# Expert stage: gathered token tiles turned by VectorE in 32x32 blocks instead of by TensorE

## The chip, the cores and the metric

The kernel runs on one core of a Trainium2 chip. The metric is the device time of one launch in microseconds (us), the median of several runs. Engines are named as in the profile: PE (TensorE's matmuls), PEld (its weight loads), DVE (VectorE), ACT (ScalarE), POOL (GpSimd) and SP (the sync engine, which here only issues transfers).

## The reference

A decoder layer on x of shape 8 x 256 x 512 in float32: self attention with 16 heads, a retention block over a context, and a mixture of experts, each with a layer norm before it and a residual sum. What matters here is the last part:

```python
logits = h @ router_w.T                       # h: 2048 tokens x 512
probs = softmax(logits)
top_vals, top_idx = top_k(probs, 4)           # of 16 experts
comb = zeros((N, 16)).at[arange(N)[:, None], top_idx].add(top_vals / top_vals.sum(-1))
g = einsum('nh,ehi->eni', h, w_gate)          # i: 352
u = einsum('nh,ehi->eni', h, w_up)
y = einsum('eni,eih->enh', silu(g) * u, w_down)
routed = einsum('enh,ne->nh', y, comb)
shared = silu(h @ sh_gate) * (h @ sh_up) @ sh_down    # i: 1408
out = routed + sigmoid(h @ sh_gate_w) * shared
```

## The kernel before

Every matrix product is done as three products of float32 parts: a value is split into a high part, rounded to the matmul's format by ScalarE, and a low part, the difference, taken by VectorE. `matmul3` (lines 73 to 75) is the helper that issues the three.

The retention stage, which comes first, normalizes each tile of 128 tokens and, in `keep_row` (line 1383), keeps a copy of the normalized rows in SBUF, one token per partition and 512 features along it. GpSimd scatters these rows into a table in HBM, `slot_rows`, in which the tokens of each expert stand together in tiles of 256.

The expert stage, `experts`, runs 79 steps of one tile of 256 tokens each: 16 shared steps, 47 routed ones (the constant ROUTED; steps R0 to R1 - 1), 16 shared ones. In each step `widen` makes gate and up (`moe_gate`, `moe_up`) and `narrow` makes down for the tile of the step before (`moe_down`). The tile must have features on partitions, `hT`, in two buffers. A shared tile is loaded from HBM in that form, already split. A routed tile comes as rows, `x_rows`, 128 partitions of two tokens' rows each, and is turned one step ahead: `flip` (lines 1867 to 1877) makes eight 128x128 transposes on TensorE into two PSUM banks, after up and before down; `hT_high` on ScalarE (line 1952) and `hT_low` on VectorE (line 2014) then read the banks and write the high and the low part.

The order on each engine is that of the code; between engines there are semaphores alone. For step n and the tile n + 1 VectorE does: the low part of the products of step n - 1 (`act_low`, line 2030), the low part of down's weights (line 2007), of gate's weights, `products` (line 2024), `hT_low`, the low part of up's weights. ScalarE does the high parts of the same things, silu, and, last in a step, copies down's result (`results`, lines 1975 and 1976) to a buffer that SP stores. SP issues per routed step: the next tile of rows (line 1775, after `flipped`, that is when the tile before has been turned), gate's and up's weights and down's (line 1791, each after the low part of the former ones is done), and the store of results (line 1796). There is one buffer for rows and one for each kind of raw weights. After the last store GpSimd gathers the routed results and VectorE adds them, beside the second 16 shared steps.

Of the kernel before, what the change touches and what calls it, by code (L numbers as in the profile page):

```python
# [39 lines left out]
CLEARS = SLOTS // (P * ZERO_ROWS)  # L40
HI, LO = 0, 1


# [749 lines left out]
def retention(nc, x, stats, xT, o, ident, neg_half, ctxT, head_w, decayT, gate_w, out_w, gamma, beta, router, xt_dram,  # L793
# [11 lines left out]
    with Space(nc, "ret") as keep:  # L805
# [362 lines left out]
        with Space(nc, "mix") as s:  # L1168
# [195 lines left out]
            def _(act):  # L1364
# [16 lines left out]
                def keep_row(t, k):  # L1381
                    act.wait_ge(xn_ready, t + 1)
                    nc.scalar.activation(rows[:, bass.ds(t, 1), :].rearrange("p a e -> p (a e)"),
                                         xn[:, k, :], ACT.Copy).then_inc(row_kept, 1)

# [204 lines left out]
def experts(nc, x, rows, exp_logits, exp_gate, ident, xt_dram, slot_rows, slot_out, w_gate, w_up, w_down, out):  # L1590
# [17 lines left out]
    with Space(nc, "moe") as s:  # L1608
        x_rows = s.sb("x_rows", [P, 2, E])
        g_raw = s.sb("g_raw", [P, EC, WP])  # L1610
# [46 lines left out]
        down_bank = [s.bank(f"down{k}") for k in range(2)]  # L1657
        x_loaded = s.sem("x_loaded")
        g_loaded = s.sem("g_loaded")
# [46 lines left out]
        def fresh(before, this):  # L1706

            return this is not None and (this == ROUTE or this != before)

        def load_index(n, this):  # L1710
# [3 lines left out]
            return this if this < SHARED // 2 else this + ROUTED  # L1714

        def width(this):
            return WI if this == ROUTE else min(WP, WS - this * WP)
# [41 lines left out]
        def _(sp):  # L1759
            def load_x(n, this):  # L1760

                if this == ROUTE:
                    dst = x_rows[:, :, :]
                    src = slot_rows.rearrange("(s t p) e -> s p t e", t=2, p=P)[bass.ds(n - R0, 1), :, :, :].rearrange(
                        "s p t e -> (s p) t e")
                    if not isinstance(n, int) or n > R0:
                        sp.wait_ge(flipped, n - R0)
                else:
                    dst = hT_of(n, slice(0, 2)).bitcast(F32)
                    src = xt_dram[bass.ds(n - start(this), 1), :, :, :, :].rearrange("b p l c s -> (b p) (l c s)")  # L1770
                    if not isinstance(n, int) or n > 1:
                        sp.wait_ge(up_done, n - 1)
                if not isinstance(n, int) or n > 0:
                    sp.wait_ge(x_loaded, 16 * n)
                sp.dma_start(dst, src).then_inc(x_loaded, 16)

# [89 lines left out]
        def _(pe):  # L1866
            def flip(n):

                pe.wait_ge(x_loaded, 16 * n + 16)
                if not isinstance(n, int) or n > R0:  # L1870
                    pe.wait_ge(hT_ready, n - R0)
                for tile in range(2):
                    for c in range(EC):
                        bank, col = flip_bank[c // 2], (c % 2) * TS + tile * P
                        last = nc.tensor.transpose(bank[:, col:col + P], x_rows[:, tile, c * P:(c + 1) * P],  # L1875
                                                   ident[:, :])
                last.then_inc(flipped, 1)

            def widen(n, this, w, w_ready, banks, banks_read, done):

                if this == ROUTE:
                    pe.wait_ge(hT_ready, n - R0 + 1)
                else:
                    pe.wait_ge(x_loaded, 16 * n + 16)
                pe.wait_ge(w_ready, load_index(n, this) + 1)
# [34 lines left out]
            def step(n, phases, counting):  # L1920
                _, before, this, after = phases
                widen(n, this, g_w, g_ready, gate_bank, silu_ready, gate_done)
                widen(n, this, u_w, u_ready, up_bank, act_ready, up_done)
                if counting:
                    count_tokens()
                if after == ROUTE:
                    flip(n + 1)
                if before is not None:
                    narrow(n - 1, before)
# [5 lines left out]
        def _(act):  # L1935
# [13 lines left out]
            def hT_high(n):  # L1949
                act.wait_ge(flipped, n - R0 + 1)  # L1950
                for k in range(2):
                    last = nc.scalar.activation(hT_of(n, HI, slice(2 * k, 2 * k + 2)), flip_bank[k][:, :], ACT.Copy)
                last.then_inc(hT_hi, 1)

# [45 lines left out]
        def _(dve):  # L2000
            def weights_low(n, this, raw, w, hi, ready):
# [3 lines left out]
                else:  # L2005
                    part = slice(0, EC), slice(0, width(this))
                nc.vector.tensor_tensor(w[:, LO, part[0], part[1]], raw[:, part[0], part[1]],  # L2007
                                        w[:, HI, part[0], part[1]], ALU.subtract).then_inc(ready, 1)

            def hT_low(n):  # L2010
                dve.wait_ge(hT_hi, n - R0 + 1)
                for k in range(2):
                    chunks = slice(2 * k, 2 * k + 2)
                    last = nc.vector.tensor_tensor(hT_of(n, LO, chunks), flip_bank[k][:, :], hT_of(n, HI, chunks),
                                                   ALU.subtract)
                last.then_inc(hT_ready, 1)

# [123 lines left out]
            def step(n, phases, own):  # L2141
# [3 lines left out]
                if fresh(before2, before):  # L2145
                    weights_low(n - 1, before, d_raw, d_w, d_hi, d_ready)
                if fresh(this, after):
                    weights_low(n + 1, after, g_raw, g_w, g_hi, g_ready)
# [134 lines left out]
```

## Time and profile before

| | |
|---|---|
| median of 3 runs | 2445.45 us (2445.17 to 2451.28) |
| span of the profiled execution, first to last instruction (the only time that the profile has) | 2445.3 us |
| PE busy | 2294.9 us, 94% of the span |
| DVE busy | 1409.2 us, 58% |
| ACT busy | 1011.3 us, 41% |
| POOL busy | 459.4 us, 19% |
| mean granted clock of TensorE | 0.977 of full speed |
| mean rate of the transfers | 142 GB/s |

Busy shares are averages over stages that differ; the stage that the change touches lies between about 1604 and 2236 us of the span, and the one that writes the rows ends near 1400 us.

### The profile page before, as it was taken

What the parts mean: (1) busy time and instruction counts of PE and PEld (TensorE: products, weight loads), DVE (VectorE), ACT (ScalarE), POOL (GpSimd) and SP (SyncE); (2) the same over time, 40 slices, a digit from 0 to 9 for tenths busy, and PEclk for the clock granted to TensorE, in tenths of its full rate; (3) what the DMA queues carried; (4) which work ended last, traced back from release to release, by engine and by line L of the source; (5) the groups of instructions that cost most, each with busy time, mean ns of one, the idle gap of its engine ahead of it and who ended that gap; (6) DMA issues with size and microseconds to landing.
All of it is one profiled execution on the core that took longest, in us unless ns stands there. A gap on an engine that the chain in (4) does not pass through costs nothing. (4 is left out here: it accounts for less than half of the span.)

```text
span 2445.3 us, 41090 instructions
## 1 busy us (share of the span) xinstructions
PE 2294.9 (94%) x14032; PEld 2021.1 (83%) x14032; DVE 1409.2 (58%) x2484; ACT 1011.3 (41%) x2099; POOL 459.4 (19%) x445
## 2 busy tenths in 40 slices
PE   3899999999999999996869799999999999999997
PEld 2788878887888888884757599999999999999986
DVE  5555565556655665555667454256666666665455
ACT  2444444444444544443432212145555555554111
POOL 1222222222222222221024106400000000000343
PEclk9999999999999999996989899999999999999998
DMA  7322132223211300000134327558777777877565
GB/s 282 114 69 68 54 119 69 69 69 120 75 54 59 103 35 34 34 17 23 46 110 129 134 112 287 208 171 244 239 244 242 241 242 240 242 240 249 166 230 206
DMA packets 155218, 347.69 MB, mean 142 GB/s; under 512 B 9377, under 2 KB 92961, under 8 KB 142497
## 3 DMA queue, kind: packets, MB, share of 16 engines
q1 hardware_dynamic: 144928, 313.49, 40.0%
q0 software_dynamic: 10240, 33.56, 4.0%
q8 instruction: 29, 0.48, 0.1%
q14 instruction: 21, 0.16, 0.0%
HBM read 250.02 MB, written 87.56 MB: 138 GB/s over the span
## 5 line engine op out<-in xcount | busy, mean ns | idle before, releaser
L73 PE MATMUL attn_bank<-weights_w,weights_xt 128*128 128x512 f32 x768 | 311.2, 405 | 13.2 <-PEq L54 7.4
L75 PE MATMUL attn_bank<-weights_w,weights_xt 128*128 128x512 f32 x768 | 304.4, 396 | 0.0
L74 PE MATMUL attn_bank<-weights_w,weights_xt 128*128 128x512 f32 x768 | 303.8, 396 | 0.0
L771 POOL TENSOR_TENSOR attn_rms<-attn_sums,all_neg_half 128x4 f32<-128x4 f32 x128 | 132.4, 1035 | 767.7 <-DVE attn_sums L637 767.7
L73 PE MATMUL moe_gate<-moe_hT,moe_g_w 128*128 (+2 forms) x916 | 258.5, 282 | 10.3 <-DVE moe_g_w L2007 10.3
L74 PE MATMUL moe_gate<-moe_hT,moe_g_w 128*128 (+2 forms) x916 | 258.9, 283 | 0.0
L75 PE MATMUL moe_gate<-moe_hT,moe_g_w 128*128 (+2 forms) x916 | 258.8, 283 | 0.0
L75 PE MATMUL moe_up<-moe_hT,moe_u_w 128*128 (+2 forms) x916 | 258.8, 283 | 0.0
L74 PE MATMUL moe_up<-moe_hT,moe_u_w 128*128 (+2 forms) x916 | 258.2, 282 | 0.0
L73 PE MATMUL moe_up<-moe_hT,moe_u_w 128*128 (+2 forms) x916 | 258.0, 282 | 0.0
L555 ACT ACTIVATE attn_probs<-attn_bank,attn_neg_max 128x256 f32<-128x256 f32 x256 | 119.1, 470 | 292.7 <-DVE attn_neg_max L660 292.7
L1861 POOL DMA_INDIRECT moe_got<-slot_out,moe_slot x64 | 68.0, 1062 | 799.7 <-DMA slot_out<-moe_y 705.2
L637 DVE TENSOR_REDUCE attn_sums<-attn_squares 128x4 f32<-128x516 f32 x128 | 88.4, 690 | 201.9 <-ACT attn_squares L535 201.4
L73 PE MATMUL moe_down<-moe_d_w,moe_act_w 128*128 128x512 f32 (+1 forms) x458 | 186.5, 407 | 14.1 <-DVE moe_act_w L2030 11.4
L73 PEld LDWEIGHTS moe_gate<-moe_hT,moe_g_w 128*128 128x128 f32 (+1 forms) x916 | 170.3, 186 | 13.9 <-DMA moe_hT<-xt_scratch 10.4
L74 PE MATMUL moe_down<-moe_d_w,moe_act_w 128*128 128x512 f32 (+1 forms) x458 | 181.2, 396 | 0.0
L73 PEld LDWEIGHTS attn_bank<-weights_w,weights_xt 128*128 128x128 f32 x768 | 146.8, 191 | 41.5 <-issue 9.9
L75 PE MATMUL moe_down<-moe_d_w,moe_act_w 128*128 128x512 f32 (+1 forms) x458 | 180.3, 394 | 0.0
L75 PEld LDWEIGHTS attn_bank<-weights_w,weights_xt 128*128 128x128 f32 x768 | 146.0, 190 | 33.7
L74 PEld LDWEIGHTS moe_gate<-moe_hT,moe_g_w 128*128 128x128 f32 (+1 forms) x916 | 170.2, 186 | 3.1
L75 PEld LDWEIGHTS moe_gate<-moe_hT,moe_g_w 128*128 128x128 f32 (+1 forms) x916 | 170.2, 186 | 0.0
L73 PEld LDWEIGHTS moe_up<-moe_hT,moe_u_w 128*128 128x128 f32 (+1 forms) x916 | 169.8, 185 | 0.0
(269 smaller groups left out, 5558.5 us busy)
## 6 DMA issues: line engine op xcount, KB each, us to landing
moe_d_raw<-in_w_down SPq DMA_DIRECT2D x47, 768.0 KB, 5.3
moe_g_raw<-in_w_gate SPq DMA_DIRECT2D x47, 704.0 KB, 6.1
moe_u_raw<-in_w_up SPq DMA_DIRECT2D x47, 704.0 KB, 5.6
moe_hT<-xt_scratch SPq DMA_DIRECT2D x32, 1024.0 KB, 5.5
weights_xt<-xt_scratch SPq DMA_DIRECT2D x31, 1024.0 KB, 6.6
slot_rows<-attn_zeros SPq DMA_DIRECT2D x24, 1024.0 KB, 8.5
moe_x_rows<-slot_rows SPq DMA_DIRECT2D x47, 512.0 KB, 4.6
slot_out<-moe_y SPq DMA_DIRECT2D x47, 512.0 KB, 6.0
```

Of the source, the lines that this page charges most:

```text
L73: nc.tensor.matmul(out, a_hi, b_lo, start=start, stop=False)
L74: nc.tensor.matmul(out, a_lo, b_hi, start=False, stop=False)
L75: return nc.tensor.matmul(out, a_hi, b_hi, start=False, stop=stop)
L555: last = nc.scalar.activation(probs[:, u % 2, tile, :], score_bank[u % 2][:, tile * S:(tile + 1) * S], ACT.Exp, bias=neg_max[:, u, tile:ti ...
L637: nc.vector.reduce_sum(sums[:, n, :], squares[:, n % 2, :, :], AX_X).then_inc(summed, 1)
L771: nc.gpsimd.tensor_tensor(rms[:, n, :], sums[:, n, :], neg_half[:, 0:HG], ALU.pow).then_inc(rms_ready, 1)
L1861: nc.gpsimd.indirect_dma_start(out=got[:, t % 2, k, :], out_offset=None, in_=slot_out, in_offset=bass.IndirectOffsetOnAxis(ap=slot[:, t, k ...
```

## The change

The rows are kept in another order of features: the four quarters of each 128-feature chunk are sorted so that all features of partition quarter q stand together. A tile of 256 tokens is then loaded as `x_blocks`, where partition 32 q + t holds, for 8 tokens, the 128 features of quarter q. One VectorE instruction, `turn`, transposes all 32x32 blocks of it into `h_full` in SBUF, features on partitions; it writes one element in eight along a row, because a block's 32 tokens stand 8 apart. `hT_high` and `hT_low` read `h_full`, in one instruction each instead of two. `turn` for tile n + 1 stands in step n between the low parts of down's and of gate's weights, and it now signals `flipped`. `flip` and its place in TensorE's order are gone. Tiles of rows and shared tiles get a semaphore each.

```diff
 def keep_row(t, k):
     act.wait_ge(xn_ready, t + 1)
-    nc.scalar.activation(rows[:, bass.ds(t, 1), :].rearrange("p a e -> p (a e)"),
-                         xn[:, k, :], ACT.Copy).then_inc(row_kept, 1)
+    nc.scalar.activation(rows[:, bass.ds(t, 1), :].rearrange("p a (q c r) -> p c (a q) r", q=QUADS, c=EC),
+                         xn[:, k, :].rearrange("p (c q r) -> p c q r", c=EC, q=QUADS),
+                         ACT.Copy).then_inc(row_kept, 1)
...
-        x_rows = s.sb("x_rows", [P, 2, E])
+        x_blocks = s.sb("x_blocks", [P, TS // BLOCK, P])
+        h_full = s.sb("h_full", [P, EC, TS])
...
                 if this == ROUTE:
-                    dst = x_rows[:, :, :]
-                    src = slot_rows.rearrange("(s t p) e -> s p t e", t=2, p=P)[bass.ds(n - R0, 1), :, :, :].rearrange(
-                        "s p t e -> (s p) t e")
                     if not isinstance(n, int) or n > R0:
                         sp.wait_ge(flipped, n - R0)
+                    src = slot_rows.rearrange("(s t) (q k) -> s q t k", t=TS, q=QUADS)
+                    sp.dma_start(x_blocks[:, :, :],
+                                 src[bass.ds(n - R0, 1), :, :, :].rearrange("s q t k -> (s q) t k")).then_inc(
+                        blocks_loaded, 16)
...
-            def flip(n):
-
-                pe.wait_ge(x_loaded, 16 * n + 16)
-                if not isinstance(n, int) or n > R0:
-                    pe.wait_ge(hT_ready, n - R0)
-                for tile in range(2):
-                    for c in range(EC):
-                        bank, col = flip_bank[c // 2], (c % 2) * TS + tile * P
-                        last = nc.tensor.transpose(bank[:, col:col + P], x_rows[:, tile, c * P:(c + 1) * P],
-                                                   ident[:, :])
-                last.then_inc(flipped, 1)
...
-                if after == ROUTE:
-                    flip(n + 1)
                 if before is not None:
                     narrow(n - 1, before)
...
             def hT_high(n):
                 act.wait_ge(flipped, n - R0 + 1)
-                for k in range(2):
-                    last = nc.scalar.activation(hT_of(n, HI, slice(2 * k, 2 * k + 2)), flip_bank[k][:, :], ACT.Copy)
-                last.then_inc(hT_hi, 1)
+
+                act.wait_ge(up_done, n - 1)
+                nc.scalar.activation(hT_of(n, HI), h_full[:, :, :].rearrange("p c n -> p (c n)"), ACT.Copy).then_inc(
+                    hT_hi, 1)
...
+            def turn(n):
+
+                dve.wait_ge(blocks_loaded, 16 * (n - R0) + 16)
+                if not isinstance(n, int) or n > R0:
+                    dve.wait_ge(hT_ready, n - R0)
+                nc.vector.transpose(h_full[:, :, :].rearrange("p c (t b) -> p b c t", t=BLOCK),
+                                    x_blocks[:, :, :].rearrange("p b (c r) -> p b c r", r=BLOCK)).then_inc(flipped, 1)
+
             def hT_low(n):
                 dve.wait_ge(hT_hi, n - R0 + 1)
-                for k in range(2):
-                    chunks = slice(2 * k, 2 * k + 2)
-                    last = nc.vector.tensor_tensor(hT_of(n, LO, chunks), flip_bank[k][:, :], hT_of(n, HI, chunks),
-                                                   ALU.subtract)
-                last.then_inc(hT_ready, 1)
+                nc.vector.tensor_tensor(hT_of(n, LO), h_full[:, :, :].rearrange("p c n -> p (c n)"), hT_of(n, HI),
+                                        ALU.subtract).then_inc(hT_ready, 1)
...
                     weights_low(n - 1, before, d_raw, d_w, d_hi, d_ready)
+                if after == ROUTE:
+                    turn(n + 1)
                 if fresh(this, after):
                     weights_low(n + 1, after, g_raw, g_w, g_hi, g_ready)
```

VectorE in the loop over the routed steps, before, from the low part of down's weights to that of up's (`moe_d_w`, `moe_g_w` and `moe_u_w` are the split weights, `moe_act_full` the products, `moe_hT` the turned tile):

```order
L2007 TENSOR_TENSOR moe_d_w<-moe_d_raw,moe_d_w 128x1536
L2002 REGISTER_ALU
L2007 TENSOR_TENSOR moe_g_w<-moe_g_raw,moe_g_w 128x4x352
L2019 REGISTER_ALU
L2024 TENSOR_TENSOR moe_act_full<-moe_up,moe_silu 128x512
L2024 TENSOR_TENSOR moe_act_full<-moe_up,moe_silu 96x256
L2014 ISA
L2014 REGISTER_ALU
L2014 TENSOR_TENSOR moe_hT<-moe_flip,moe_hT 128x512
L2014 ISA
L2014 TENSOR_TENSOR moe_hT<-moe_flip,moe_hT 128x512
L2007 TENSOR_TENSOR moe_u_w<-moe_u_raw,moe_u_w 128x4x352
```

The same place with the change:

```order
L2003 TENSOR_TENSOR moe_d_w<-moe_d_raw,moe_d_w 128x1536
L2008 ISA
L2011 STREAM_TRANSPOSE moe_h_full<-moe_x_blocks 128x8x128
L1998 REGISTER_ALU
L2003 TENSOR_TENSOR moe_g_w<-moe_g_raw,moe_g_w 128x4x352
L2020 REGISTER_ALU
L2025 TENSOR_TENSOR moe_act_full<-moe_up,moe_silu 128x512
L2025 TENSOR_TENSOR moe_act_full<-moe_up,moe_silu 96x256
L2016 ISA
L2016 REGISTER_ALU
L2016 TENSOR_TENSOR moe_hT<-moe_h_full,moe_hT 128x1024
L2003 TENSOR_TENSOR moe_u_w<-moe_u_raw,moe_u_w 128x4x352
```

One instruction has come in, the block transpose, ahead of the low part of gate's weights, and the tile's low part is one instruction of 1024 elements.

TensorE in the same loop before, where up ends and down begins:

```order
L75 MATMUL moe_up<-moe_hT,moe_u_w 96x256
L1869 ISA
L1875 MATMUL moe_flip<-all_ident,moe_x_rows 128x128 x8
L1899 REGISTER_ALU
L1901 REGISTER_ALU
L73 MATMUL moe_down<-moe_d_w,moe_act_w 128x512
```

And with the change:

```order
L77 MATMUL moe_up<-moe_hT,moe_u_w 96x256
L1896 REGISTER_ALU
L1898 REGISTER_ALU
L75 MATMUL moe_down<-moe_d_w,moe_act_w 128x512
L76 MATMUL moe_down<-moe_d_w,moe_act_w 128x512
```

The eight transposes and the wait ahead of them are gone, and down follows up. SP's order of transfers has not moved; the tile's load is now of shape 128x8x128 instead of 128x2x512.

## Rows read from the trace of the kernel before

**Rows 1.** The page, its head.

```profile
span 2445.3 us, 41090 instructions
```

**Rows 2.** Windows, routed steps: us, busy us per engine (instructions), clock, DMA share, GB/s.

```profile
1604.00:2236.00 632.00, 632.00 (x4564) 595.82 (x4563) 385.87 (x423) 357.01 (x506) 0.00 (x0) 1.00 0.78 239
```

**Rows 3.** Chain that ended last, one turning of 47: start us, us, what.

```profile
2217.04 0.87 PE moe_flip L1875 x8
```

**Rows 4.** Timeline of PE, a routed step: start us, us, instruction.

```profile
1801.56 0.28 PE L73 MATMUL moe_gate<-moe_hT,moe_g_w 128*128 x1
...
1810.08 1.04 PE L1875 MATMUL moe_flip<-all_ident,moe_x_rows 128*128 128x128 f32 x8
1810.87 0.47 PE L73 MATMUL moe_down<-moe_d_w,moe_act_w 128*128 128x512 f32 x1
...
1815.12 0.28 PE L73 MATMUL moe_gate<-moe_hT,moe_g_w 128*128 x1
```

**Rows 5.** Timeline of PE, the last routed step.

```profile
2235.47 0.28 PE L73 MATMUL moe_gate<-moe_hT,moe_g_w 128*128 128x256 f32 x1
...
2243.99 0.40 PE L73 MATMUL moe_down<-moe_d_w,moe_act_w 128*128 128x512 f32 x1
...
2248.11 0.28 PE L73 MATMUL moe_gate<-moe_hT,moe_g_w 128*128 128x256 f32 x1
```

**Rows 6.** Timeline of DVE, the step of rows 4; idle time before in brackets.

```profile
1805.15 1.76 DVE L2007 TENSOR_TENSOR moe_d_w<-moe_d_raw,moe_d_w 128x1536 fp32r<-128x1536 f32 x1 [0.36 <-ACT moe_d_w L1944]
1808.17 1.62 DVE L2007 TENSOR_TENSOR moe_g_w<-moe_g_raw,moe_g_w 128x1408 fp32r<-128x1408 f32 x1 [1.26 <-ACT moe_g_w L1947]
1810.34 1.02 DVE L2024 TENSOR_TENSOR moe_act_full<-moe_up,moe_silu 128x512 f32<-128x512 f32 x2 [0.54 <-PE moe_up L75]
1812.67 1.29 DVE L2014 TENSOR_TENSOR moe_hT<-moe_flip,moe_hT 128x512 f32 x2 [1.32 <-ACT moe_hT L1952]
1813.88 1.61 DVE L2007 TENSOR_TENSOR moe_u_w<-moe_u_raw,moe_u_w 128x1408 fp32r<-128x1408 f32 x1
```

**Rows 7.** Timeline of ACT, the same step.

```profile
1806.77 1.37 ACT L1947 ACTIVATE moe_g_w<-moe_g_raw 128x1408 fp32r<-128x1408 f32 x1
1811.29 1.09 ACT L1952 ACTIVATE moe_hT<-moe_flip 128x512 f32 x2 [3.15 <-PE moe_flip L1875]
...
1815.40 0.60 ACT L1975 ACTIVATE moe_y<-moe_down 128x512 f32<-128x512 f32 x1 [1.76 <-PE moe_down L75]
```

**Rows 8.** DVE's groups by shape: count, busy us, mean ns, idle us before.

```profile
L2089 DVE TENSOR_REDUCE moe_member<-moe_onehot 128x256 bf16<-128x1024 f32 x1 | 1.9, 1948 | 0.0
...
L2007 DVE TENSOR_TENSOR moe_g_w<-moe_g_raw,moe_g_w 128x1024 fp32r<-128x1024 f32 x1 | 1.2, 1226 | 3.2 <-ACT moe_g_w L1947 3.2
...
L2121 DVE TENSOR_REDUCE moe_place_k<-moe_picked 128x64 f32<-128x1024 f32 x1 | 1.2, 1221 | 0.0
```

**Rows 9.** Timeline of SP's transfers, the same step: time of issue.

```profile
1807.70 0.41 SPq L1796 DMA_DIRECT2D slot_out<-moe_y  x1
1811.37 0.41 SPq L1775 DMA_DIRECT2D moe_x_rows<-slot_rows  x1
1812.04 0.59 SPq L1791 DMA_DIRECT2D moe_g_raw<-in_w_gate  x1
```

**Rows 10.** The page's DMA issues: count, KB each, median us to landing.

```profile
moe_x_rows<-slot_rows SPq DMA_DIRECT2D x47, 512.0 KB, 4.6
slot_out<-moe_y SPq DMA_DIRECT2D x47, 512.0 KB, 6.0
...
mix_xs<-second_xT SPq DMA_DIRECT2D x16, 512.0 KB, 3.6
```

**Rows 11.** Queues, 1271 to 1299 us, then two routed steps: packets, MB, share.

```profile
q1 hardware_dynamic: 4831, 2.43, 29.7%
...
q1 hardware_dynamic: 3477, 6.53, 78.9%
```

**Rows 12.** The kept rows' line: count, ns min/median/max, first and last start.

```profile
L1383 ACT ACTIVATE all_rows<-mix_xn x16: 612/623/627, 1296.1 to 1392.0; 128x512 f32 x12, 128x512 f32<-128x512 f32 x4
```

More of the change, by code:

```diff
@@ L41 @@
 HI, LO = 0, 1
+QUADS = 4
+BLOCK = P // QUADS
 class Space:
@@ L1657, in experts @@
         down_bank = [s.bank(f"down{k}") for k in range(2)]
-        x_loaded = s.sem("x_loaded")
+        blocks_loaded = s.sem("blocks_loaded")
+        hT_loaded = s.sem("hT_loaded")
         g_loaded = s.sem("g_loaded")
@@ L1714, in load_index, with shared_index @@
             return this if this < SHARED // 2 else this + ROUTED
+        def shared_index(n, this):
+            return n if this < SHARED // 2 else n - ROUTED
         def width(this):
@@ L1772, in load_x @@
                         sp.wait_ge(up_done, n - 1)
-                if not isinstance(n, int) or n > 0:
-                    sp.wait_ge(x_loaded, 16 * n)
-                sp.dma_start(dst, src).then_inc(x_loaded, 16)
+                    if not isinstance(n, int) or n > 0:
+                        sp.wait_ge(hT_loaded, 16 * shared_index(n, this))
+                    sp.dma_start(dst, src).then_inc(hT_loaded, 16)
             def expert(n, this):
@@ L1883, in widen @@
                 else:
-                    pe.wait_ge(x_loaded, 16 * n + 16)
+                    pe.wait_ge(hT_loaded, 16 * shared_index(n, this) + 16)
                 pe.wait_ge(w_ready, load_index(n, this) + 1)
```

## The prediction

> **What bounds the kernel now.** I read the span first [rows 1]: 2445.3 us in the profiled execution, 0.15 under the 2445.45 median of the runs shown, so its rows can be taken off that median directly. Then the windows by stage, because the change acts in one stage: from 1604 to 2236 us, the routed experts, TensorE is busy for 632.00 of 632.00 us at a granted clock of 1.00, VectorE for 385.87 (61%) and ScalarE for 357.01 (56%) [rows 2]. A stage in which one engine never rests is set by that engine's work, and the chain that ended last agrees: it runs through TensorE there, and each turning of a token tile stands on it with 0.87 us [rows 3]. There are 47 routed tiles, so 47 such pieces.
>
> TensorE's timeline of one step shows the parts [rows 4]: gate from 1801.56, then up, the eight transposes from 1810.08, down from 1810.87, the next gate at 1815.12. The period is 13.56 us. The last routed step turns nothing, as a shared tile comes next, and is otherwise the same work [rows 5]: gate at 2235.47, down at 2243.99, next gate at 2248.11, so 12.64 us. The difference is 0.92, more than the 0.87 of the chain: the transposes take 0.79 until down starts, and down itself takes 4.25 behind them against 4.12 behind up.
>
> **What is removed.** All 376 transposes, from the one engine that is never idle: 47 x 0.92 = 43.2 us. Bounds: 47 x 0.87 = 40.9 from the chain, 43.2 from the step that has none. I take 43.2, because that step is a measurement of the very sequence that remains.
>
> **What is added, and what hides it.** All times here count from a gate's start, 1801.56 in [rows 4].
>
> VectorE gets one block transpose T of 128x1024 elements, after its low part of the down weights, which ends at 1806.91, that is 5.35 [rows 6]. T has no row of its own. At least it could cost nothing; the nearest rows of 1024 elements from SBUF to SBUF take 1.22 to 1.23 us, and one whose reading steps over 64 bytes takes 1.95 [rows 8]. The transpose writes with a step of 32 bytes, so I take 1.95, the row it resembles most in its steps, and keep 0 and 3.9 (twice it, were a block first filled and then drained) as ends.
>
> By that, T ends at 7.30. The gate weights' low part, which had been waiting for ScalarE until 8.14 - 1.53 = 6.61 (1808.14 in [rows 7]), starts at 7.35 and ends at 8.97 (1.62); products waits for up (8.52 without the transposes, plus the 0.26 that stood between in [rows 4, 6]), so it starts at 9.0 and ends at 10.05 (1.02); ScalarE's rounding of the turned tile needs only T, no longer up and the transposes, and is done by about 8.4 (1.09 in [rows 7], with as many elements); the low part of the tile follows products at once and takes 1.23 [rows 8], to 11.3. The next gate wants it at 12.64. That leaves 1.3 us. Up's weights follow (1.61), to 13.0, and are wanted at 12.64 + 4.26. So the 0.92 is not given back to a wait as long as T is under 12.64 - 5.35 - (1.62 + 1.02 + 1.23 + 0.2 for handovers) = 3.2 us. Price beyond: the next step's start on VectorE is released by the end of down and not by the gate, so the chain closes over two steps, 2p = 12.64 + 9.4 + T, and half of the excess is paid per step. The gain is gone where p is 13.56, at T near 5.1; VectorE's own sum (385.87 x 13.56 / 632 = 8.3 a step, plus T) reaches 13.56 at 5.3.
>
> Two statements of the Trainium skill speak against the change. The first is about the store: that reduction which steps over 64 bytes took 1948 ns where one of as many elements in order took 1221 [rows 8]. The Trainium skill, SBUF — State Buffer, section Door 1: The DMA port swizzle, says that accesses run at full rate only while they stay in one 16-byte line and pay for each new line; the two rows agree for reading, and no row here shows it for writing. By the row the sum loses nothing; a T over 3.2 us would be needed, and by the rule, if a new line on every write cost several cycles, case (c) below is what would come of it. The second is VectorE: DVE Perf Modes, section Rules for kernel authors, in the Trainium skill, which advises TensorE for a 128x128 transpose whose result may lie in PSUM, as it may here. The rows say that this path costs 0.92 of the busiest engine a step; by the rule the old form would stay the better, which is the no-gain case below. That page's table in The three transpose paths has 311 ns for 128x128 in bf16 on VectorE; eight of those would be 2.5 us (an estimate), and the sum by it is the same, as it is under 3.2.
>
> The load of a tile on the sync queue is now 1024 pieces of 512 bytes instead of 256 of 2 KB. In a window with nothing but 512-byte pieces, 2.43 MB take 29.7% of 28 us of the 16 engines [rows 11], so 512 KB take 1.79 us of them; at the mean of the routed steps (6.53 MB in 78.9% of 27.12 us, 10.70 us a step) they took 1.72 [rows 11]. Those pieces come from SBUF, these from HBM, so the bounds are +0.07 and four times today's, +5.2 (each piece as dear as a row now). I take 0.1 to 0.4: 11 us in a step of 12.64. The load is issued when the tile before is turned, at 6.7 to 7.3 of a step instead of 9.8 (1811.37 in [rows 9]), and is wanted 11 us later; it landed in 4.6 [rows 10], and the 512-byte load of the same size in 3.6 [rows 10]. The gate weights, queued behind it on SP, leave at 9.0 instead of 10.5 (1812.04 in [rows 9]); they too are only earlier.
>
> The tile's row is written by ScalarE in 16 runs of 32 elements, 16 times, 0.62 us each now [rows 12], in a stage where only the last two would delay the end; I allow +0.2 us, at most 1.2.
>
> **Sum.** 2445.45 - 43.2 + 0.2 = 2402.4 us.
>
> **Rivals.**
> (a) *Crowded queue, part of the gain.* The result store leaves at 6.1 (1807.70), lands in 6.0 at the median [rows 9, 10], and must land before ScalarE's next copy into the same tile, at 13.84 now (1815.40 in [rows 7]) and 12.9 then. The tile load and the gate weights now start right behind it. If it landed in 9 us, that copy, and after it T, would come 2.2 late; 1.3 of that is slack, half of the rest is paid: 0.45 a step, 21 us, so 2424. For it: the engines go from 79% to about 87%. Against it: the store is ahead in the queue, and it has 0.8 to spare before it delays anything. A T of 3.9 belongs here too: p = 11.0 + 1.95 = 12.97, 15.5 us given back, 2418.
> (b) *The pieces make the DMA engines the bound, slower.* The place is the tile load. From +1.94 us a step the 16 engines need more than 12.64; from +2.86 more than 13.56, and the kernel is slower than before. With pieces as dear as rows, 10.70 + 5.2 = 15.9 a step, 47 x 2.34 = +110: 2555. Against it: the 1.79 above. For it: no bulk read of 512-byte pieces from HBM has a row.
> (c) *VectorE becomes the bound, slower.* If the 32-byte step and four passes over an element came together, T = 7.8 and a step is 8.3 + 7.8 = 16.1: 2564. It decides from T near 5.1, 5 ns an element; the dearest row here is 1.9.
> (d) *No gain.* The transposes were cover for something else, and the next gate starts no earlier. Against it: the step without them in [rows 5], where every other wait of a routed step is present and TensorE went on at 12.64. 2445.
>
> **Chances.** Forecast 0.80, (a) 0.09, (b) 0.04, (c) 0.04, (d) 0.03. Faster: 0.80 + 0.09 = 0.89; same 0.03; slower 0.08. About 0.3%, 7 us, is what a measurement of this kernel tells from no change, and the gain of the likeliest case is six times that. Its own range is 2398 to 2410: the two bounds of the removal, 2402 and 2404.6, the rows' 1.2, and some us of the final gather, in which the runs of before differ by up to 6 (2445.17 to 2451.28). The given range, 2396 to 2425, takes in (a) and leaves out (b) to (d), with 0.11.
>
> **What would show it.** Right: routed steps of about 12.64 in TensorE's timeline, without idle time before gate or down; a block transpose between 1.2 and 2 us right behind the down weights' low part; the low part of the tile done 1 us or more before gate; tile loads landing within 5 us at a DMA share under 0.9. Wrong: TensorE waiting before gate for the low part of the tile (T too long), or VectorE waiting for the tile load (pieces too dear), or ScalarE's copy of results waiting for the store.

## The result and the profile after

The changed kernel takes 2507.23 us (median of 4 runs, 2505.77 to 2508.68) against 2447.26 us for the kernel before on the same chip (4 runs, 2445.17 to 2451.28): a ratio of 1.0249 with an interval of 1.0233 to 1.0265. It is 60 us slower. Forecast was 2402.4, with 0.08 for slower.

The page's head and its chain that ended last, against [rows 1, 3]; the two chain lines are shares of the span by engine and by line.

```profile
span 2506.9 us, 40204 instructions
...
DMA 24%; PE 14%; DVE 4%; POOL 1%; issue 1%; ACT 0%; SPq 0%; POOLq 0%; DVEq 0%; ACTq 0%
DMA moe_x_blocks<-slot_rows 22%; DVE moe_h_full L2011 4%; PE moe_gate L75 2%; DMA moe_got<-slot_out,moe_slot 2%; PE moe_gate L76 2%; PE moe_gate L77 2%; PE moe_up L77 2%; PE moe_up L76 2%; PE moe_up L75 2%; PE moe_down L75 1%; PE moe_down L76 1%; PE moe_down L77 1%; POOL moe_got L1870 1%; DVE all_x L2050 0%; DMA moe_g_raw<-in_sh_gate 0%
```

The chain no longer runs through TensorE in the routed steps: 22% of the span is one transfer, the tile's load. The windows view shows the same stretch as [rows 2] (busy us per engine with instructions, then the granted clock, DMA share and GB/s).

```profile
1604.00:2236.00 632.00, 568.90 (x3802) 525.52 (x3802) 429.92 (x383) 327.11 (x420) 0.00 (x0) 0.95 0.68 216
```

TensorE now rests for 63 of 632 us, and the DMA engines are not full either: 0.68, less than the 0.78 before. A transfer is the bound while the 16 engines rest a third of the time. The chain in order of time, around one step (start us, us, what), says how it closes on itself.

```profile
1801.25 2.20 DVE moe_h_full L2011
...
1803.62 12.77 DMA moe_x_blocks<-slot_rows
1816.39 0.02 issue
1816.41 2.22 DVE moe_h_full L2011
```

There is one buffer for the tile's blocks. So the load is issued when the tile before is turned, takes 12.77 us until it lands, and then VectorE turns it: 12.77 + 2.20 + 0.19 for handing over = 15.16 us from turn to turn, against a step of 13.56 before [rows 4]. Over all 47 turns the spacing is (2286.3 - 1594.9) / 46 = 15.03 us in the mean, by the line's row (count, ns min/median/max, first and last start in us):

```profile
L2011 DVE STREAM_TRANSPOSE moe_h_full<-moe_x_blocks x47: 2118/2196/2242, 1594.9 to 2286.3; 128x1024 f32<-128x1024 f32 x47
```

VectorE's timeline of the changed kernel shows the wait for the load in brackets (start us, us, instruction):

```profile
1805.74 1.01 DVE L2025 TENSOR_TENSOR moe_act_full<-moe_up,moe_silu 128x512 f32<-128x512 f32 x2
1806.67 1.21 DVE L2016 TENSOR_TENSOR moe_hT<-moe_h_full,moe_hT 128x1024 f32 x1
...
1816.41 2.21 DVE L2011 STREAM_TRANSPOSE moe_h_full<-moe_x_blocks 128x1024 f32<-128x1024 f32 x1 [2.02 <-DMA moe_x_blocks<-slot_rows]
```

TensorE's timeline of the same step shows the wait that follows from it, gate for the low part of the tile:

```profile
1808.28 0.38 PE L75 MATMUL moe_gate<-moe_hT,moe_g_w 128*128 x1 [2.03 <-DVE moe_hT L2016]
```

Why 12.77 us for a load that took 4.6 as rows [rows 10]? The windows of 2 us show what moves while it is under way:

```profile
1803.60:1805.60 2.00, 2.00 (x10) 1.66 (x9) 1.40 (x1) 1.51 (x2) 0.00 (x0) 1.00 0.94 360
1805.60:1807.60 2.00, 0.65 (x3) 0.19 (x1) 2.00 (x4) 1.38 (x1) 0.00 (x0) 1.00 0.37 124
1807.60:1809.60 2.00, 1.32 (x8) 1.33 (x9) 1.82 (x2) 0.27 (x1) 0.00 (x0) 0.83 0.27 80
1809.60:1811.60 2.00, 2.00 (x12) 2.00 (x11) 0.34 (x1) 2.00 (x5) 0.00 (x0) 0.50 0.29 80
1811.60:1813.60 2.00, 2.00 (x16) 2.00 (x16) 1.65 (x3) 1.00 (x1) 0.00 (x0) 0.82 0.45 91
```

For some 7 us the share stands at 0.27 to 0.37 and the rate at 80 GB/s, where windows around it have 0.94 and 360: about 0.27 x 16 = 4.3 engines' worth of work. The rest of the 12.77 us passes at both ends, beside older transfers (0.94 in the first window) and beside the weights that follow (0.45 and rising in the last). SP's timeline (start, us, transfer) shows that the queue is held up meanwhile; against [rows 9], the issue of gate's weights takes 6.22 us instead of 0.59:

```profile
1803.62 0.65 SPq L1774 DMA_DIRECT2D moe_x_blocks<-slot_rows  x1
1806.00 6.22 SPq L1800 DMA_DIRECT2D moe_g_raw<-in_w_gate  x1
1812.33 0.64 SPq L1800 DMA_DIRECT2D moe_u_raw<-in_w_up  x1
```

And what stands in that queue lands late; here is the median us from issue to landing, of the page; for the store it was 6.0 before [rows 10]:

```profile
moe_g_raw<-in_w_gate SPq DMA_DIRECT2D x47, 704.0 KB, 12.0
...
slot_out<-moe_y SPq DMA_DIRECT2D x47, 512.0 KB, 9.2
```

The theory that the experiments test: **few engines**. The load's source is written with the four feature quarters as its outermost part (`"s q t k -> (s q) t k"`), and the transfer is dealt to four of the 16 DMA engines. Those four carry 256 pieces each; the other twelve have nothing, because the next transfers wait behind it. Rivals: **dear pieces** (512-byte pieces from HBM are slow each, the prediction's (b)), and **sync queue** (what costs is that SP can't issue what stands behind the load).

### The profile page after: what moved, and what is told of

Same layout as the page of the kernel before. It is cut to its first block and busy times, and to the rows that moved or that the text cites. A ratio compares the mean times of both kernels' runs of the same rounds, so it can differ in the third digit from the quotient of the medians.

```text
span 2506.9 us, 40204 instructions
## 1 busy us (share of the span) xinstructions
PE 2284.2 (91%) x13656; PEld 2000.1 (80%) x13656; DVE 1499.7 (60%) x2484; ACT 1015.0 (40%) x2052; POOL 459.4 (18%) x445
## 5 line engine op out<-in xcount | busy, mean ns | idle before, releaser
L75 PE MATMUL moe_gate<-moe_hT,moe_g_w 128*128 (+2 forms) x916 | 276.2, 302 | 79.3 <-DVE moe_hT L2016 69.0
L76 PE MATMUL moe_gate<-moe_hT,moe_g_w 128*128 (+2 forms) x916 | 272.5, 297 | 0.0
L77 PE MATMUL moe_gate<-moe_hT,moe_g_w 128*128 (+2 forms) x916 | 271.9, 297 | 0.0
L75 PEld LDWEIGHTS moe_gate<-moe_hT,moe_g_w 128*128 128x128 f32 (+1 forms) x916 | 184.3, 201 | 98.0 <-issue 83.5
L76 PEld LDWEIGHTS moe_gate<-moe_hT,moe_g_w 128*128 128x128 f32 (+1 forms) x916 | 184.2, 201 | 1.4
L77 PEld LDWEIGHTS moe_gate<-moe_hT,moe_g_w 128*128 128x128 f32 (+1 forms) x916 | 184.0, 201 | 0.0
L75 PEld LDWEIGHTS attn_bank<-weights_w,weights_xt 128*128 128x128 f32 x768 | 145.8, 190 | 41.4 <-issue 9.9
```

Of the source, the lines that this page charges most:

```text
L75: nc.tensor.matmul(out, a_hi, b_lo, start=start, stop=False)
L76: nc.tensor.matmul(out, a_lo, b_hi, start=False, stop=False)
L77: return nc.tensor.matmul(out, a_hi, b_hi, start=False, stop=stop)
```

## The experiments

Ratios are to the kernel before on the same chip, with their intervals.

| run | us | ratio |
|---|---|---|
| four loads | 2406.08 | 0.983 (0.9814 to 0.9846) |
| two loads | 2797.0 | 1.143 (1.1399 to 1.1461) |
| before, on four | 2494.3 | 1.0198 (1.0172 to 1.0224) |
| scalar queue | 2663.41 | 1.0884 (1.0842 to 1.0925) |
| eight engines meant, joined | 2403.66 | 0.9839 (0.9813 to 0.9865) |
| wide pieces | 2400.58 | 0.9832 (0.9806 to 0.9859) |
| wide pieces, scalar queue | 2401.66 | 0.9828 (0.9802 to 0.9855) |
| turned twice | 2427.5 | 0.9938 (0.9916 to 0.9959) |
| one load, spread | 2400.63 | 0.9813 (0.9791 to 0.9835) |
| eight engines, apart | 2402.13 | 0.9815 (0.9785 to 0.9845) |

### Four loads

```diff
-                    sp.dma_start(x_blocks[:, :, :],
-                                 src[bass.ds(n - R0, 1), :, :, :].rearrange("s q t k -> (s q) t k")).then_inc(
-                        blocks_loaded, 16)
+                    for q in range(QUADS):
+                        sp.dma_start(x_blocks[q * BLOCK:(q + 1) * BLOCK, :, :],
+                                     src[bass.ds(n - R0, 1), q, :, :].rearrange("s t k -> (s t) k")).then_inc(
+                            blocks_loaded, 16)
...
-                dve.wait_ge(blocks_loaded, 16 * (n - R0) + 16)
+                dve.wait_ge(blocks_loaded, 64 * (n - R0) + 64)
```

> The changed kernel, but the tile's load is four transfers, one for each feature quarter (32 rows of partitions each), with the same 1024 pieces of 512 bytes. Theory, few engines: the load as one transfer, whose source has the four quarters as its outermost part, moves on about four of the 16 DMA engines (DMA share 0.27 to 0.37 from 1805.6 to about 1813 us), and that is why steps are 15.2 us. Four transfers whose outermost part is 32 should use all 16: share over 0.7 while they move, the wait for the tile load gone, steps of 12.64 to 12.8 us, 2402 to 2412 us, a ratio to the kernel before of 0.982 to 0.987. Rival, dear pieces: 512-byte pieces from HBM are slow each; their number and size are unchanged here, so about 2507 us. Rival, sync queue: what stands behind the load on SP is held up by issuing it; there are now four issues in place of one, so 2507 us or more.

It took 2406.08 us, 101 us less than the changed kernel and 41 less than before: a version that beats both. The wait for the tile is gone; VectorE's turns follow each other by 12.64 us and come at once behind down's weights:

```profile
1802.73 1.76 DVE L2004 TENSOR_TENSOR moe_d_w<-moe_d_raw,moe_d_w 128x1536 fp32r<-128x1536 f32 x1 [0.36 <-ACT moe_d_w L1940]
1804.41 2.16 DVE L2012 STREAM_TRANSPOSE moe_h_full<-moe_x_blocks 128x1024 f32<-128x1024 f32 x1
...
1817.05 2.17 DVE L2012 STREAM_TRANSPOSE moe_h_full<-moe_x_blocks 128x1024 f32<-128x1024 f32 x1
```

In the windows, TensorE has no idle time again:

```profile
1604.00:2220.00 616.00, 616.00 (x4383) 579.70 (x4382) 473.71 (x437) 374.28 (x478) 0.00 (x0) 1.00 0.85 256
```

The pieces are as many and as long as in the changed kernel, and SP has three more issues, so dear pieces and a queue held up by issuing both fall.

### Two loads

```diff
...
+                    for h in range(2):
+                        sp.dma_start(x_blocks[h * 2 * BLOCK:(h + 1) * 2 * BLOCK, :, :],
+                                     src[bass.ds(n - R0, 1), 2 * h:2 * h + 2, :, :].rearrange(
+                                         "s q t k -> (s q) t k")).then_inc(blocks_loaded, 16)
...
```

> The changed kernel, but the tile's load is two transfers of two feature quarters each, pieces of 512 bytes as before. Few engines: a transfer whose outermost part is 2 should use two engines, and if both take the same two, these carry 512 pieces each: of the 0.69 x 16 x 15.2 = 168 engine-us in a step of the changed kernel the load has about 24, so 12 us on each of two engines on top of the 9.0 us of everything else, 21 us a step, about 2780 us. If the two transfers take different pairs, about 2507. Dear pieces and sync queue: about 2507, or a little less, as two transfers run side by side.

2797.0 us, or (2797.0 - 2447.5) / 47 + 13.56 = 21.0 us a step, which is what few engines gave if both transfers take the same two. One of its windows while the loads move has a share of 0.14, near 2 / 16 = 0.125, at 44 GB/s, about half the rate of four engines:

```profile
1820.00:1822.00 2.00, 2.00 (x20) 2.00 (x19) 0.00 (x0) 0.00 (x0) 0.00 (x0) 1.00 0.14 44
```

### The kernel before, on four engines

```diff
-                    src = slot_rows.rearrange("(s t p) e -> s p t e", t=2, p=P)[bass.ds(n - R0, 1), :, :, :].rearrange(
-                        "s p t e -> (s p) t e")
+                    dst = x_rows[:, :, :].rearrange("p t e -> p (t e)")
+                    src = slot_rows.rearrange("(s b a t) e -> s a b (t e)", t=2, a=4, b=P // 4)[
+                        bass.ds(n - R0, 1), :, :, :].rearrange("s a b k -> (s a) b k")
```

> The kernel before, with its tile's row load written with an outermost part of four, in 128 pieces of 4 KB; the tokens of a tile land in another order, so the routed results go to other tokens of the same expert tile. Nothing is turned by VectorE here. Few engines: the load's 1.72 x 16 = 27.5 engine-us fall on four engines, 6.9 us each beside the 9.0 of the rest, 15.9 a step against 13.56: 2490 to 2555 us, ratio 1.02 to 1.045, with a DMA share near 0.3 while the load moves. Dear pieces: pieces are longer than before, so no change, 2445 us. Sync queue: 128 pieces take no longer to issue than 256, no change, 2445 us.

2494.3 us, a ratio of 1.0198: the way of dealing alone, with pieces of 4 KB and no turn on VectorE, makes the kernel before slower. It is at the low end of the expectation: (2494.3 - 2447.5) / 47 + 13.56 = 14.56 us a step, where the sum of work on four engines gave 15.9, so that sum is too high by over a microsecond here. SP is not held up here: behind this load, with 128 / 4 = 32 pieces for each engine, it issues gate's weights in 0.58 us, and the kernel is slower all the same. SP's timeline:

```profile
1812.67 0.58 SPq L1792 DMA_DIRECT2D moe_g_raw<-in_w_gate  x1
```

What waits is another thing than in the changed kernel: the gate weights, queued behind the load, land in 11.3 us (6.1 in the kernel before). The row of the page's issues:

```profile
moe_g_raw<-in_w_gate SPq DMA_DIRECT2D x47, 704.0 KB, 11.3
```

And VectorE's timeline, where their low part is held up for 5.46 us:

```profile
1810.87 1.63 DVE L2008 TENSOR_TENSOR moe_g_w<-moe_g_raw,moe_g_w 128x1408 fp32r<-128x1408 f32 x1 [5.46 <-ACT moe_g_w L1948]
```

### The load on ScalarE's queue

```diff
...
             def hT_high(n, more):
                 act.wait_ge(flipped, n - R0 + 1)
+                if more:
+                    load_blocks(act, n + 1)
...
```

`load_blocks` is the changed kernel's transfer, word for word.

> The changed kernel, but the tile's load (still one transfer with four quarters outermost) is issued from ScalarE's queue, right behind its wait for the turned tile, and nothing stands behind it on SP. Few engines: four engines still carry 6 us of it beside 9.0 of the rest, so steps stay at 15.0 us or more, 2495 to 2520 us. Sync queue: the gate weights no longer wait 6.2 us to be issued, so steps go to 12.64 to 13.6 us, 2402 to 2450. Dear pieces: about 2507, as long as the load itself is what VectorE waits for.

2663.41 us: slower than any of the three allowed for. The sync queue theory falls, as gate's weights are now issued in 0.58 us and the kernel lost 156 us more. Few engines gave a lower bound that holds, and a range that misses by 143 us. The trace shows where: the load is issued at 1811.28 and its tile is turned at 1829.15, 17.9 us later, with VectorE idle for 9.86 of them. ScalarE's timeline:

```profile
1811.28 0.55 ACTq L1768 DMA_DIRECT2D moe_x_blocks<-slot_rows  x1
```

VectorE's timeline:

```profile
1829.15 2.02 DVE L2014 STREAM_TRANSPOSE moe_h_full<-moe_x_blocks 128x1024 f32<-128x1024 f32 x1 [9.86 <-DMA moe_x_blocks<-slot_rows]
```

The trace tells the two queues apart, SP's as q1 and ScalarE's, which has the load alone, as q10 (packets, MB, share of the 16 engines). The first row is of 1813 to 1815 us, when the load moves alone, the second of 1818 to 1826, when SP's transfers move beside it, and the last two are of 1826 to 1828:

```profile
q10 hardware_dynamic: 281, 0.14, 25.3%
...
q10 hardware_dynamic: 350, 0.18, 11.3%
...
q1 hardware_dynamic: 63, 0.19, 24.2%
q10 hardware_dynamic: 14, 0.01, 1.2%
```

Alone, the load has a share of 25.3%, which is 4/16, and moves 281 packets in 2 us. Beside SP's transfers it moves 350 in 8 us, less than a third of that rate. SP's transfers suffer too: from 1826 to 1828 they have 24.2%, again about four engines' worth. On one queue the load was ahead of gate's and up's weights; on two it shares its four engines with them, and comes out late. That the two queues take turns on these engines fits these rates, but no run shows the turns themselves.

### Wide pieces, and the same on ScalarE's queue

```diff
-                    src = slot_rows.rearrange("(s t) (q k) -> s q t k", t=TS, q=QUADS)
-                    sp.dma_start(x_blocks[:, :, :],
-                                 src[bass.ds(n - R0, 1), :, :, :].rearrange("s q t k -> (s q) t k")).then_inc(
+                    src = slot_rows.rearrange("(s p b) e -> s p (b e)", p=P, b=2)
+                    sp.dma_start(x_blocks[:, :, :].rearrange("p b k -> p (b k)"),
+                                 src[bass.ds(n - R0, 1), :, :].rearrange("s p k -> (s p) k")).then_inc(
```

> The changed kernel with the tile's load as one transfer of 128 pieces of 4 KB with the 128 partitions outermost; partitions then hold other rows than the turn needs, so the routed results are those of a scrambled tile. Few engines: all 16 are used, steps of 12.64 us, 2400 to 2408 us, and what it is below the run with four loads is the price of the 512-byte pieces and the three further issues, at most 6 us. Dear pieces: the pieces are eight times longer, so it would be far below the run with four loads, by over 0.5%.

> The load of 128 pieces of 4 KB over 128 partitions (scrambled tile, as in the run with wide pieces), issued from ScalarE's queue at the place where the one on four engines took 2663 us. Few engines: a transfer on all 16 shares them evenly with what SP's queue has there, so 2400 to 2415 us. Rival, ScalarE's queue itself (the issue ahead of the rounding of the tile, or two queues at once) cost the 156 us: 2550 us or more.

2400.58 and 2401.66 us, on the chip on which the joined run below, again four loads, took 2403.66. The ratios overlap: the 512-byte pieces and three more issues have no price in time that these runs can tell. And ScalarE's queue costs nothing once the load is on all engines, so the 156 us of that run belong to the four engines, not to the queue alone. (That holds for pieces of 4 KB; pieces of 512 bytes over all engines were not run on ScalarE's queue.)

### Eight engines, joined and apart

Both are edits of the run with four loads. The joined form:

```diff
-                                     src[bass.ds(n - R0, 1), q, :, :].rearrange("s t k -> (s t) k")).then_inc(
-                            blocks_loaded, 16)
+                                     src[bass.ds(n - R0, 1), q, :, :].rearrange(
+                                         "s (a b) k -> (s a) b k", a=8)).then_inc(blocks_loaded, 16)
```

The form apart has `"s (b a) k -> (s a) b k"` in its place.

> Four transfers of 512-byte pieces as in the run with four loads, but the source of each is written with an outermost part of 8 instead of 256. Few engines: each of eight engines then carries an eighth of the load, which took 33 engine-us in the run with four loads, 4.2 us, beside the 9.0 of everything else: 13.1 us a step against 12.64, so about 2428 us, ratio 0.99; with pieces that overlap better, down to 2408. Rival, four transfers side by side are what helped, not the engines: 2406 us, ratio 0.983, DMA share as in the run with four loads.

> Four loads, one for each quarter, whose source has an outermost part of 8 that can't be joined with the next part (every eighth row), so tokens land scrambled within a tile; the run that was to have eight engines showed the joined form, its load being counted in by 16 engines as before. Few engines: the load is counted in by 8 engines; each carries 24/8 = 3.0 to 33/8 = 4.2 us of it beside 9.0 us of everything else, 12.0 to 13.2 us a step against 12.64, so 2400 to 2430 us, and the load lands later than the 4.1 us of four loads on 16. Rival, any load that is not on all 16 engines is held up in proportion, half as many engines as 16 giving a third of what four engines cost: 2435 us or more.

The joined form was no test: its 8 x 32 rows stand at even distances, and the trace counts its loads in as those of the run with four loads. It is a second run of the same thing, 2403.66 us. The form apart took 2402.13 us: with eight engines the load fits in, and no turn waits for it. A price shows on SP, where one issue of gate's weights takes 2.12 us instead of 0.58 and the next 0.59 (0.60 in the median of 47), and on ScalarE, which from 1604 to 2220 us waits 14 times for the store and 17 times for gate's weights, 58 us in all, as it does not with four loads. TensorE is busy throughout. SP's timeline of the form apart:

```profile
1808.13 2.12 SPq L1801 DMA_DIRECT2D moe_g_raw<-in_w_gate  x1
...
1821.91 0.59 SPq L1801 DMA_DIRECT2D moe_g_raw<-in_w_gate  x1
```

Its windows:

```profile
1604.00:2220.00 616.00, 616.00 (x4387) 579.72 (x4386) 475.12 (x434) 374.24 (x479) 1.18 (x1) 1.00 0.81 255
```

### One load, spread over the partitions

```diff
-                    src = slot_rows.rearrange("(s t) (q k) -> s q t k", t=TS, q=QUADS)
+                    src = slot_rows.rearrange("(s c t) (q k) -> s (t q) c k", t=BLOCK, c=TS // BLOCK, q=QUADS)
                     sp.dma_start(x_blocks[:, :, :],
-                                 src[bass.ds(n - R0, 1), :, :, :].rearrange("s q t k -> (s q) t k")).then_inc(
+                                 src[bass.ds(n - R0, 1), :, :, :].rearrange("s p c k -> (s p) c k")).then_inc(
```

> The changed kernel with its load still one transfer of 1024 pieces of 512 bytes; only their order differs: each of the 128 partitions, now the outermost part, takes eight pieces (every 128th of the tile), so the tile is scrambled. Few engines: 16 engines share it, steps of 12.64 us, 2398 to 2410 us, as with four loads. Rival, it was the cutting into four transfers that helped: about 2507 us, as the transfer is one again. Dear pieces: about 2507 us as well, as the pieces are the same.

2400.63 us. One transfer, one issue, the same 1024 pieces of 512 bytes: only the order in which the source is written differs from the changed kernel, and the ratio goes from 1.0249 to 0.9813. With the runs above, this leaves few engines alone. (The tile is scrambled, so this is a measurement and not a version to use; four loads keep the tokens in place.)

The trace's records of single packets show the same from the other side: a 512-byte packet took 27 ns in the median in the changed kernel, with two loads, with four, and as one spread load. 1024 of them are 27.6 us of one engine: 13.8 on each of two, 6.9 on each of four, 1.7 on each of 16. In the median a piece costs the same in all of them; what differs is how many engines share the pieces.

Two windows price the pieces, first that of the run with wide pieces:

```profile
1604.00:2220.00 616.00, 616.00 (x4393) 580.29 (x4391) 471.55 (x433) 373.36 (x478) 2.23 (x3) 1.00 0.77 255
```

And that of the one load, spread:

```profile
1604.00:2220.00 616.00, 616.00 (x4392) 580.17 (x4391) 472.36 (x433) 373.32 (x478) 2.13 (x2) 1.00 0.79 255
```

0.02 of 12.64 us, about 0.25 us of the 16 engines a step as the shares are rounded to 0.01, is what pieces of 512 bytes cost more than pieces of 4 KB.

The number of engines can also be counted. The trace records every increment of the semaphore by which a transfer tells that it has landed; divided by the number of transfers (47, 94 or 188):

| source's outermost part | increments for one load |
|---|---|
| 2 (two loads) | 282 / 94 = 3 |
| 4 (the changed kernel; the load on ScalarE's queue) | 235 / 47 = 5 |
| 4 (the kernel before, on four) | (747 - 512) / 47 = 5 |
| 8 (eight engines, apart) | 1692 / 188 = 9 |
| 128 (one load, spread; wide pieces) | 752 / 47 = 16 |
| 128 (the kernel before) | (1264 - 512) / 47 = 16 |
| 256, and 8 joined (four loads) | 3008 / 188 = 16 |

In the two rows of the kernel before, the 32 loads of shared tiles count on the same semaphore, and at 16 each they are the 512.

The Trainium skill, DMA: Bandwidth & Descriptors, section Why a DMA increments its semaphore by 16 and not by 1, has the rule for it: the number of engines k is the largest one up to 16 that divides the outermost sizes of both sides, and each of the k posts one increment while the issuer posts the rest at once. By that 2, 4 and 8 give 3, 5 and 9 increments, if the rest is recorded as one, and the trace agrees in every row. It also says that a transfer of the sync queue takes the lowest-numbered k engines; the 21.0 us of the run with two loads agree, as two transfers must have met on the same two.

### Turned twice

```diff
...
+                nc.vector.transpose(h_spare[:, :, :].rearrange("p c (t b) -> p b c t", t=BLOCK),
+                                    x_blocks[:, :, :].rearrange("p b (c r) -> p b c r", r=BLOCK))
                 nc.vector.transpose(h_full[:, :, :].rearrange("p c (t b) -> p b c t", t=BLOCK),
                                     x_blocks[:, :, :].rearrange("p b (c r) -> p b c r", r=BLOCK)).then_inc(flipped, 1)
```

> The run with four loads, and VectorE turns each tile a second time into a buffer that nothing reads, right ahead of the turn that is used, so 2.16 us more stand at the place of the turn. The prediction's sum: slack up to T = 3.2, half of the excess paid, a step of (12.64 + 9.4 + 4.32) / 2 = 13.18 us, 47 x 0.54 = 25 us more than with four loads, 2431 us. Rival, VectorE's idle 2.4 + 0.35 us a step take it all: 2406 us. Rival, the whole excess of 1.1 us is paid each step: 2459 us. Rival, no slack: 47 x 2.16 = 101 us more, 2507.

2427.5 us, 24 more than the run with four loads on the same chip (the joined one, 2403.66); the prediction's sum gave 25. The turns that are used follow each other by (2206.6 - 1600.8) / 46 = 13.17 us in the mean, where the sum gave 13.18, and with four loads by (2183.6 - 1599.5) / 46 = 12.70. First the row of four loads:

```profile
L2012 DVE STREAM_TRANSPOSE moe_h_full<-moe_x_blocks x47: 2118/2162/2199, 1599.5 to 2183.6; 128x1024 f32<-128x1024 f32 x47
```

And that of turned twice:

```profile
L2015 DVE STREAM_TRANSPOSE moe_h_full<-moe_x_blocks x47: 2142/2172/2216, 1600.8 to 2206.6; 128x1024 f32<-128x1024 f32 x47
```

## Why the prediction was wrong

**The step that failed** is the load of the tile: "I take 0.1 to 0.4: 11 us in a step of 12.64", with its "wanted 11 us later" against a landing in 3.6 to 4.6. The term was worked out as a load on the mean of the 16 engines, and for that the pieces were priced about rightly: 1.79 us of the 16 engines for a load, where 1024 packets of 27 ns are 1.7. A step of the run with four loads has 0.85 x 12.64 = 10.74 us of the 16 engines and one of the single spread load 0.79 x 12.64 = 9.99, against 0.78 x 13.56 = 10.58 before [rows 2]. But the row load of [rows 10] has the 128 partitions outermost, and the changed source has 4. The question was not what the pieces cost but who carries them. The load then takes 12.77 us, and since the tile has one buffer, its cycle is landing + turn + 0.19; it fits into 12.64 only up to a landing of 12.64 - 2.20 - 0.19 = 10.25 us. The prediction had that limit, as "wanted 11 us later", but never asked what a later landing does: landing, turn and next issue then set the step by themselves. The outermost part stands in the diff.

**Rival (a)**, the crowded queue, was seen too, though not as the bound: the store landed in 9.2 us, near the 9 that it supposed, and from 1650 to 2250 us ScalarE's copy waited for it (us in all, times, longest):

```profile
ACT moe_y L1971 <- DMA slot_out<-moe_y: 88.1, 38, 3.1
```

The chain does not run through that wait, and it comes from the four engines as well: with four loads the store lands in 6.1 us and the copy waits for TensorE alone.

**Rival (b)**, slower through the tile load, had the place and the sign right, and the sentence that VectorE would be seen waiting for the load. Its mechanism, pieces as dear as rows that fill the 16 engines, fell: the share sank to 0.68, and one load of the same pieces over 16 engines is as fast as wide pieces. That its 2555 comes within 48 us of the measured time is luck, as the reason was another.

**The removal**, 47 x 0.92 = 43.2 us, is right to about 2 us. With the load on all engines the steps shown are 12.64 us, as in [rows 5]. The waits view gives the total: GpSimd, done early, waits for the last store of the routed results; here is the row of before (us in all, times, longest).

```profile
POOL moe_got L1861 <- DMA slot_out<-moe_y: 705.2, 1, 705.2
```

The same row of the changed kernel:

```profile
POOL moe_got L1870 <- DMA slot_out<-moe_y: 770.3, 1, 770.3
```

And of the run with four loads:

```profile
POOL moe_got L1871 <- DMA slot_out<-moe_y: 662.1, 1, 662.1
```

705.2 - 662.1 = 43.1, and the medians differ by 2447.52 - 2406.08 = 41.4. In the changed kernel the wait is 65.1 us longer than before; 59.2 of that is the later start of GpSimd's first gather, 2325.0 against 2265.8 us, and the rest an earlier start of the wait. The forecast of 2402.4 is, to 3.7 us, the time of the kernel with this one transfer written otherwise.

**The turn** was taken at 1.95 us; it is 2.20 (the median of 47 is 2196 ns, 2118 to 2242), inside the bounds and dearer than any row it was read from [rows 8]. It cost nothing, as the slack of 3.2 us allowed: four loads keep 12.64. Turned twice agrees with the slack and the price beyond it, 24 us measured for 25 worked out. So rival (c) was rightly small, and at 4.3 us of turning the kernel is still 0.6% faster than before.

**No gain** (d), which leaned on the Trainium skill's advice for TensorE (VectorE: DVE Perf Modes, section Rules for kernel authors), is answered by the run with four loads: here VectorE's way is 41 us faster, because TensorE was the engine that never rested [rows 2].

**The gate weights** "too are only earlier" failed with the load: issued from 1806.00 on, that issue ended at 1812.22, and they landed in 12.0 us. **The kept rows** were given 0.2 us too much: 623 ns in the median, as in [rows 12].

Left open: how much of the loss a second tile buffer would hide with the load still on four engines. It was not tried.

## What to carry to other kernels

When a change rewrites a transfer's access pattern, read its outermost size on both sides first: four there meant four engines, 60 us lost instead of 41 gained, and no row of the old pattern can price that. A low DMA share with a transfer on the critical chain is the sign of it, and the share times 16 tells about how many engines work. For a load into a single buffer, write its cycle down (landing, use, handing over) and compare it with the step.

## What the runs showed of the hardware that was not expected

A transfer of many pieces on few engines holds up the issuing engine itself: the next issue on SP took 6.22 us behind 256 pieces for each of four engines, but 0.58 behind 32 for each of four, and 0.60 in the median, 2.14 at most, behind four loads with 32 each for eight. Moving the load to a queue of its own made it later, 17.9 us from issue to turn instead of 12.8. And the clock fell after the wait: after TensorE's 2.03 us of idle time at 1808.28, its granted clock is 0.50 from 1809.6 to 1811.6, the lower of its two levels (1.2 of 2.4 GHz), where the kernel before and the one with four loads have 1.00 in the routed stage. With two loads TensorE does nothing from 1806 to 1810 us and has 0.50 from 1810 to 1816. That this costs time in the changed kernel is not shown, as its chain runs through the load.
